# A scan and a mixture of experts in one kernel: softplus on another route, a gate on another engine, GpSimd's additions in another order, two loads in place of one, and a copy moved from ScalarE to VectorE

## The chip, the cores and the metric

The kernel runs on one core of a Trainium2 chip. The metric is the time of one execution on the device, in microseconds (us).

## What is computed

The input x is 4096 rows of 256. Both halves work on its layer norm, xn, and the output is their sum with x.

```python
xz = xn @ in_proj_w.T                 # 4096 x 1024, split into x_in and z
x_in = silu(causal_conv4(x_in) + conv_b)
dbc = x_in @ x_proj_w.T               # delta_in (512), B (16), C (16)
delta = softplus(delta_in @ dt_proj_w.T + dt_proj_b)
A = -exp(A_log)                       # 512 x 16
h = exp(delta * A) * h + delta * B * x_in     # one time step; h is 512 x 16
y = sum_states(h * C) + D * x_in
out = x + (y * silu(z)) @ out_proj_w.T + moe(xn)   # 8 experts, top 2, gelu, F = 1024
```

## The kernel before, in words

Time is cut into 16 chunks J of T = 256 rows. Inside a chunk there are 16 steps k: the channel tile c = k // 4 (4 tiles of 128 channels) and the quarter of the states q = k % 4 (4 states each). One step handles 128 x 1024 elements: ScalarE makes the four decays (`decay`, four Exp activations into PSUM tile `hs`), GpSimd makes the input term (`make_u`, dx times B into `u`, and then a small addition at the head of each row that carries the state in from the chunk before, `edge`), VectorE runs the scan over them in place in `hs`, saves the last column (`carry`) and multiplies by C into `prod`. GpSimd then folds `prod` from four states to two (`halve`) and to one (`quarter`), and TensorE adds the quarters up in PSUM tile `ysum` by multiplying with the identity (`sum_states`). `u`, `hs`, `prod` and `half` each have two buffers.

Two chunks make a group g of 32 steps kk; there are 8 groups, and groups 1 to 6 are one hardware loop. All engines run the same list of steps, each in its own order of instructions, and semaphores hold them together. On each engine the work of other kinds is hung on steps by hand, through the constants at the top. Between the steps of chunk J the projections of chunk J + 1 are prepared: the in-projection and the convolution at k = 1 to 4 (`X_AT`: `x_proj` on TensorE, `first_tap` on ScalarE, `later_taps` on VectorE), B and C at k = 7, the delta projection at `DELTA_AT`, softplus, dx = delta * x_in, the z projection at `Z_AT` and its silu at k = 15. All of them pass through one PSUM bank, `pj`, which is handed over by `pj_full` (TensorE has written it) and `pj_free` (it has been read). In groups 1 to 6 the 72 expert blocks also run, 12 to a group, at the steps `H_AT`: a transpose of 128 rows (`block_T`, one step ahead), the copy of the transpose from PSUM to `xsT` (`copy_xsT`), the first matmuls (`block_h`), gelu in two halves on ScalarE, each block between two table loads, the second matmuls (`block_y`) one step later, and a copy and a store two steps later. In the first group GpSimd also scatters rows (64 indirect DMAs, at steps 7 to 28), in the last it gathers them. There the folding is left out, and TensorE sums all four states of `prod`.

`skip_term` adds D * x_in to the sum in `ysum` and frees `ysum` for the next channel tile; `gate` multiplies by silu(z). `finish_delta` takes the larger of delta and its softplus, makes dx, makes the argument of the decay over the boundary between chunks (`a_first`, whose Exp is `first_decay`) and resets the first column of delta. SyncE issues nearly all transfers in one queue in program order, and waits in that order: B and C of the next chunk (`load_bc`, four quarters, each broadcast to 128 partitions), the rows xnT for the projections (`load_xnT`), and the experts' weights and rows (`block_loads`, `block_rows`), whose waits are on TensorE's h and on stores.

Of the kernel before, what the change touches and what calls it, by code (L numbers as in the profile page):

```python
# [28 lines left out]
ALU = mybir.AluOpType  # L29
# [6 lines left out]
P = 128  # L36
# [34 lines left out]
DELTA_AT = (9, 10)  # L71
Z_AT = (11, 12)
SOFTPLUS_AT = 12
DX_AT = 13
# [10 lines left out]
SP_CUT = 30.0  # L85
# [40 lines left out]
def mamba_moe_kernel(nc, x, in_wT, conv_w, conv_b, xp_w, bc_wT, dt_wT, dt_b, A_log, D_skip, out_wT,  # L126
                     gate_w, w1, w2, out):
    with ExitStack() as ctx:
# [90 lines left out]
        def hs_bank(J):  # L219
# [20 lines left out]
        first_arg, first_ready, decay_ready = sem("first_arg"), sem("first_ready"), sem("decay_ready")  # L240
# [9 lines left out]
        sp_min, sp_exp, sp_ln, delta_ready, dx_ready = (  # L250
            sem("sp_min"), sem("sp_exp"), sem("sp_ln"), sem("delta_ready"), sem("dx_ready"))
        z_ready = sem("z_ready")
        bc_stored = sem("bc_stored")
        bc_in = [sem(f"bc_in{q}") for q in range(NQ)]
# [28 lines left out]
        def _(sp):  # L283
# [22 lines left out]
            def load_bc(J, par, q):  # L306
# [8 lines left out]
                rows = bc_d[par:par + 1].rearrange("o (h s) t -> o h (s t)", h=2)  # L315
                nc.sync.dma_start(bc[:, :, SQ * q:SQ * q + SQ, :].rearrange("p h s t -> p h (s t)"),
                                  rows[:, :, SQ * q * T:SQ * (q + 1) * T].broadcast_to([P, 2, SQ * T])
                                  ).then_inc(bc_in[q], 16)
# [8 lines left out]
            for q in range(NQ):  # L327
                load_bc(0, 0, q)
# [40 lines left out]
            def body(g, first=False, last=False):  # L369
                blocks = not (first or last)  # L370
                for kk in range(GS):
                    ci, k = kk // STEPS, kk % STEPS
                    J = 2 * g + ci
                    if k == Z_AT[1] + 1 and not last:
                        sp.wait_ge(pj_full, pj_index(J, PJ_Z + 1) + 1)
                        load_xnT(J + 2)
                    if k == BC_AT + 1 and not (last and ci == 1):
                        store_bc(J + 1, 1 - ci)
                    if k > STEPS - NQ and not (last and ci == 1):
                        load_bc(J + 1, 1 - ci, k - 1 - (STEPS - NQ))  # L380
                    if k == 0 and not (first and ci == 0):
                        load_bc(J, ci, NQ - 1)
# [71 lines left out]
        def _(pool):  # L454
# [34 lines left out]
            def make_u(g, kk):  # L489
# [5 lines left out]
                if k == 0:  # L495
                    pool.wait_ge(dx_ready, J + 1)
                if c == 0:
                    pool.wait_ge(bc_in[q], 16 * (J + 1))
                wait(pool, scan_done, K - 1)
                at_zero = isinstance(J, int) and J == 0  # L500
                ins = nc.gpsimd.tensor_tensor(  # L501
                    u[:, kk % 2, 0:states * T].rearrange("p (s t) -> p s t", s=states),
                    dx[:, ci, c, :].unsqueeze(1).broadcast_to([P, states, T]),
                    bc[:, 0, SQ * q:SQ * q + states, :], ALU.mult)
                if at_zero:
                    ins.then_inc(u_done, 1)
                    return
                ins.then_inc(u_main, 1)
                if q == 0:
# [6 lines left out]
                    pool.wait_ge(edge_ready, CT * (J - 1) + c + 1)  # L516
                pool.wait_ge(u_main, K - STEPS + 1)
                if states < SQ:
                    pool.wait_ge(own_u, len([i for i in range(kk + 1) if shared_u(g, i)]))
                heads = u[:, kk % 2, :].rearrange("p (s t) -> p s t", s=SQ)[:, :, 0]  # L520
# [18 lines left out]
            def gate(g, ci, c):  # L539

                J = 2 * g + ci
                if c == 0:
                    pool.wait_ge(z_ready, J + 1)
                pool.wait_ge(y_skip, CT * J + c + 1)
                nc.gpsimd.tensor_tensor(gz[:, ci % 2, c, :], xin[:, ci % 2, c, :], gz[:, ci % 2, c, :],  # L545
                                        ALU.mult).then_inc(gated, 1)

            def body(g, first=False, last=False):
                for kk in range(GS):
                    before = (g, kk - 1) if kk > 0 else (g - 1, GS - 1)  # L550
                    folded = not ((last and kk > 0) or (first and kk - 1 < FOLD_FROM))
# [7 lines left out]
                    if last and kk == 0:  # L559
                        gate(g, -1, CT - 2)  # L560
                    if (first or last) and kk % 4 == 1 and not (first and kk in (1, GS - 3)):
                        gate(g, (kk - 5) // STEPS, (kk // 4 - 1) % CT)
# [19 lines left out]
            gate(GROUPS - 1, 1, CT - 1)  # L582
# [4 lines left out]
        def _(act):  # L587
# [22 lines left out]
            def first_decay(J):  # L610

                act.wait_ge(first_arg, J)
                wait(act, edge_ready, CT * (J - 1))
                nc.scalar.activation(a_first[:], a_first[:], ACT.Exp).then_inc(first_ready, 1)
# [32 lines left out]
            def softplus(J, par):  # L647
# [675 lines left out]
```

## Time and profile before

| what | value |
|---|---|
| median of 3 runs | 1516.08 us (1510.91 to 1518.23) |
| the profiled execution | 1512.13 us, of which the span from first to last instruction is 1510.3 us |
| TensorE busy | 1180.2 us, 78% of the span |
| VectorE busy | 1259.7 us, 83% |
| ScalarE busy | 954.5 us, 63% |
| GpSimd busy | 1240.5 us, 82% |
| mean granted TensorE clock | 0.897 of full speed |
| mean DMA rate | 155 GB/s |

The first scan starts at 72.67 us. The first group runs from there to 288.1 us, the six looped groups to 1300.1 us, the last group and the end to 1510.3 us. In the rows DVE is VectorE, ACT ScalarE, POOL GpSimd, PE TensorE's matmuls, PEld its weight loads, SP SyncE. An engine's idle time counts only where the engine is on the path that sets the end.

### The profile page before, as it was taken

To read this page: it belongs to the slowest core of one execution; us is meant where nothing else is said; L and a number is where in the kernel's file an instruction comes from. 1 tells how busy PE (TensorE), PEld (TensorE's weight loads), DVE (VectorE), ACT (ScalarE), POOL (GpSimd) and SP (SyncE) were. 2 spreads that over 40 slices of the span, in tenths; PEclk is the share of its full clock that TensorE was granted. 3 is DMA by queue.
4 is the path that set the end of the run, shared out by engine and by line. 5 is a ranking of instruction groups with operands and counts; after the bars stand their busy time and mean duration, and the time that the engine had idled before them with its cause. 6 is when DMAs were issued, how large, how long until landed. Compare 5 with 4: busy or idle time off the path is not lost.

```text
span 1510.3 us, 22959 instructions
## 1 busy us (share of the span) xinstructions
PE 1180.2 (78%) x6118; PEld 998.0 (66%) x6119; DVE 1259.7 (83%) x1398; ACT 954.5 (63%) x1737; POOL 1240.5 (82%) x1160
## 2 busy tenths in 40 slices
PE   5776466387997989797988979797989979656555
PEld 2664354376886878786877868777878868545343
DVE  5487975689888888789988888888898888798996
ACT  1532442477877787877877777777878777543421
POOL 3135776799998989899998999799998999876795
PEclk9986877699999999999998999898999999788776
DMA  9752511834545363635345363636355453523532
GB/s 316 269 203 91 181 56 60 321 108 151 172 134 185 110 213 93 221 109 190 122 149 188 120 189 104 206 122 195 120 150 170 134 178 117 184 85 120 158 112 76
DMA packets 104530, 233.41 MB, mean 155 GB/s; under 512 B 13921, under 2 KB 61537, under 8 KB 102113
## 3 DMA queue, kind: packets, MB, share of 16 engines
q1 hardware_dynamic: 92976, 211.37, 42.8%
q0 software_dynamic: 6144, 16.79, 3.5%
q10 hardware_dynamic: 5296, 3.79, 0.9%
q8 instruction: 66, 1.08, 0.3%
q14 instruction: 48, 0.39, 0.1%
HBM read 190.75 MB, written 41.16 MB: 154 GB/s over the span
## 4 chain that ended last, share of the span: by engine, by line
POOL 40%; PE 23%; DVE 14%; issue 11%; DMA 6%; ACT 2%; ACTq 1%; POOLq 1%; SPq 1%; DVEq 0%
POOL u L501 21%; POOL half L528 10%; DVE hs L986 6%; PE m L1181 5%; PE pj L1116 4%; DMA bc<-bc_d 4%; PE m L1194 4%; PE ysum L1152 4%; POOL quart L536 3%; PE pj L1133 2%; DVE prod L1002 2%; POOL gz L545 2%; DMA yrows_d<-xs 2%; POOL w1s L485 2%; PE pj L1105 2%
## 5 line engine op out<-in xcount | busy, mean ns | idle before, releaser
L501 POOL TENSOR_TENSOR u<-dx,bc 128x1024 f32<-128x1024 f32 (+1 forms) x256 | 596.4, 2330 | 112.2 <-DMA bc<-bc_d 39.2
L986 DVE TENSOR_TENSOR_SCAN hs<-hs,u 128x1024 f32<-128x1024 f32 x256 | 586.8, 2292 | 121.8 <-POOL u L521 76.8
L686 ACT ACTIVATE hs<-delta,a_neg 128x256 f32<-128x256 f32 x1024 | 426.1, 464 | 279.5 <-DVE prod L1002 278.3
L1181 PE MATMUL m<-xsT,w1s 128*128 128x128 f32 x2304 | 298.1, 293 | 93.2 <-ACT xsT L662 93.2
L1181 PEld LDWEIGHTS m<-xsT,w1s 128*128 128x128 f32 x2304 | 291.3, 207 | 108.1 <-issue 97.1
L1002 DVE TENSOR_TENSOR prod<-hs,bc 128x1024 f32<-128x1024 f32 x256 | 312.9, 1222 | 0.5
L1152 PE MATMUL ysum<-prod,ident 128*128 128x256 f32 x480 | 159.3, 494 | 142.9 <-DVE xin L917 91.8
L1194 PE MATMUL m<-w2s,hT 128*128 x1152 | 260.4, 379 | 0.0
L528 POOL TENSOR_TENSOR half<-prod 128x512 f32<-128x512 f32 x196 | 248.7, 1269 | 0.0
L1194 PEld LDWEIGHTS m<-w2s,hT 128*128 128x128 f32 x1152 | 217.2, 190 | 28.6
L1152 PEld LDWEIGHTS ysum<-prod,ident 128*128 128x128 f32 x480 | 115.6, 250 | 181.3 <-issue 98.5
L536 POOL TENSOR_TENSOR quart<-half 128x256 f32<-128x256 f32 x196 | 155.4, 793 | 21.4 <-POOL half L528 7.2
L675 ACT ACTIVATE hT<-m 128x512 f32<-128x512 f32 x144 | 84.7, 597 | 76.0 <-PE m L1181 75.3
L941 DVE SCALAR_TENSOR_TENSOR dx<-pj,cw,dx 128x256 f32<-128x256 f32 x192 | 92.6, 482 | 39.8 <-ACT dx L626 35.2
L1116 PE MATMUL pj<-xin,w_dt 128*128 128x256 f32 x512 | 118.5, 385 | 4.0 <-DVE delta L889 3.8
L1152 PE MATMUL ysum<-quart,ident 128*128 128x256 f32 x392 | 110.6, 385 | 10.2 <-DVE xin L917 5.4
L1116 PEld LDWEIGHTS pj<-xin,w_dt 128*128 128x128 f32 x512 | 97.4, 192 | 20.4 <-DVE delta L889 7.0
L756 ACT ACT_TABLE_LOAD x72 | 92.4, 1283 | 1.3
L760 ACT ACT_TABLE_LOAD x72 | 92.4, 1283 | 1.3
L476 POOL DMA_INDIRECT rows_d<-w2s,pos x64 | 63.4, 991 | 27.4 <-issue 18.7
L1152 PEld LDWEIGHTS ysum<-quart,ident 128*128 128x128 f32 x392 | 72.5, 193 | 19.7 <-POOL quart L536 11.1
L521 POOL TENSOR_TENSOR u<-u,edge 128x4 f32<-128x4 f32 x240 | 58.2, 242 | 32.4 <-DVE u L979 13.1
(123 smaller groups left out, 1260.0 us busy)
## 6 DMA issues: line engine op xcount, KB each, us to landing
w1s<-w SPq DMA_DIRECT2D x147, 512.0 KB, 4.1
bc<-bc_d SPq DMA_DIRECT2D x64, 1024.0 KB, 7.4
rows_d<-w1s SPq DMA_DIRECT2D x10, 1024.0 KB, 15.8
xs<-rows_d SPq DMA_DIRECT2D x74, 128.0 KB, 2.3
yrows_d<-xs SPq DMA_DIRECT2D x72, 128.0 KB, 4.2
w2s<-w SPq DMA_DIRECT2D x8, 1024.0 KB, 8.2
w2s<-x SPq DMA_DIRECT2D x8, 512.0 KB, 12.8
xnT_d<-w2s SPq DMA_DIRECT2D x16, 256.0 KB, 6.1
```

The source lines that it names most:

```text
L501: ins = nc.gpsimd.tensor_tensor(u[:, kk % 2, 0:states * T].rearrange("p (s t) -> p s t", s=states), dx[:, ci, c, :].unsqueeze(1).broadcast ...
L528: nc.gpsimd.tensor_tensor(half[:, kk % 2, :], prod[:, kk % 2, 0:SQ * T // 2], prod[:, kk % 2, SQ * T // 2:SQ * T], ALU.add).then_inc(half_ ...
L536: nc.gpsimd.tensor_tensor(quart[:, kk % 8, :], half[:, kk % 2, 0:T], half[:, kk % 2, T:2 * T], ALU.add).then_inc(quarter_done, 1)
L686: ins = nc.scalar.activation(hs[:, kk % 2, s * T:(s + 1) * T], delta[:, ci, c, :], ACT.Exp, scale=a_neg[:, c, SQ * q + s:SQ * q + s + 1])
L756: nc.scalar.preload_act_table_set("gelu_apprx_tanh_and_others")
L941: ins = nc.vector.scalar_tensor_tensor(out=xc[:, par, c, :], in0=pj[:, tap:tap + T], scalar=cw[:, c, tap:tap + 1], in1=xc[:, par, c, :], o ...
L986: nc.vector.tensor_tensor_scan(hs[:, kk % 2, :], hs[:, kk % 2, :], u[:, kk % 2, :], 0.0, ALU.mult, ALU.add).then_inc(scan_done, 1)
L1002: nc.vector.tensor_tensor(prod[:, kk % 2, :], hs[:, kk % 2, :], bc[:, 1, SQ * q:SQ * q + SQ, :].rearrange("p s t -> p (s t)"), ALU.mult).t ...
L1116: ins = nc.tensor.matmul(pj[:, T * j:T * j + T], w_dt[:, c, e0:e0 + P], xin[:, ci, c, :], start=(c == 0), stop=(c == CT - 1))
L1152: ins = nc.tensor.matmul(ysum[:, 0:T], ident[:], src, start=(q == 0 and j == 0), stop=(q == NQ - 1 and j == n - 1))
L1181: ins = nc.tensor.matmul(bank(m, hf)[:, P * f:P * f + P], w1s[:, hi % 3, kd, P * f:P * f + P], xsT[:, kd, :], start=(kd == 0), stop=(kd == ...
L1194: ins = nc.tensor.matmul(bank(m, "y")[:, 0:D], hT[:, f, :], w2s[:, bass.ds(e * (FT * D) + f * D, D)], start=(f == 0), stop=(f == FT - 1))
```

## The change

Softplus is computed as relu(v) + ln(1 + exp(-|v|)) in place of max(v, ln(1 + exp(min(v, 30)))). ScalarE now does it, pair of channel tiles by pair, straight on the PSUM bank `pj`, and VectorE adds the two parts (`add_log`), which is what frees `pj`. dx is made in two halves (`make_dx`). `a_first` is made by ScalarE alone, as an Exp with a per-partition scale. The steps of delta, softplus, dx and z move: delta at 8 and 10 (were 9 and 10), z at 13 and 14 (were 11 and 12).

The gate moves from GpSimd to VectorE, which now writes y into `ysum` in place and multiplies from there; TensorE's next sum waits for `gated` instead of `y_skip`.

GpSimd's order in a step becomes: edge (every fourth step), make_u, quarter of the step before last, the addition of the edge, halve of the last step. It was: make_u, edge, its addition, halve, quarter, and at every fourth step a gate.

A load of B and C of 1024 KB becomes two of 512 KB. That of B waits for `u_done` and is issued a step earlier than that of C, which waits for `mul_done` as before. `load_xnT` comes at k = 15 (was 13).

VectorE copies the transposed rows of an expert block to `xsT`, after the product of the step; ScalarE did so after its decays.

```diff
-DELTA_AT = (9, 10)
-Z_AT = (11, 12)
-SOFTPLUS_AT = 12
-DX_AT = 13
+DELTA_AT = (8, 10)
+SOFTPLUS_AT = (9, 12)
+DX_AT = (10, 13)
+FIRST_AT = 14
+Z_AT = (13, 14)
...
+                    if k >= STEPS - NQ and not (last and ci == 1):
+                        load_b(J + 1, 1 - ci, k - (STEPS - NQ))
+                    if k > STEPS - NQ and not (last and ci == 1):
+                        load_c(J + 1, 1 - ci, k - 1 - (STEPS - NQ))
...
                     if not (last and kk == GS - 1):
-                        make_u(g if kk < GS - 1 else g + 1, (kk + 1) % GS)
-                    if folded:
-                        halve(*before)
-                        quarter(*before)
-                    if not (first or last) and kk % 4 == 0:
-                        gate(g, (kk - 8) // STEPS, ((kk - 1) // 4 - 1) % CT)
...
+                        make_u(*ahead)
+                    if not ((last and kk > 1) or (first and kk - 2 < FOLD_FROM)):
+                        quarter(*((g, kk - 2) if kk > 1 else (g - 1, GS + kk - 2)))
+                    if not (last and kk == GS - 1):
+                        add_edge(*ahead)
+                    if not ((last and kk > 0) or (first and kk - 1 < FOLD_FROM)):
+                        halve(*((g, kk - 1) if kk > 0 else (g - 1, GS - 1)))
...
+            def softplus(J, par, pair):
+
+                act.wait_ge(pj_full, pj_ahead(J, PJ_DT + pair) + 1)
+                if pair == 0:
+                    wait(act, exp_done, STEPS * (J - 1))
+                for j in range(2):
+                    c = 2 * pair + j
+                    nc.scalar.activation(delta[:, par, c, :], pj[:, T * j:T * j + T], ACT.Relu, bias=dtb[:, c:c + 1])
+                for j in range(2):
+                    c = 2 * pair + j
+                    ins = nc.scalar.activation(pj[:, T * j:T * j + T], pj[:, T * j:T * j + T], ACT.Abs,
+                                               bias=dtb[:, c:c + 1])
+                ins.then_inc(sp_abs, 1)
+                act.wait_ge(sp_abs, 2 * J + pair + 1)
+                nc.scalar.activation(pj[:], pj[:], ACT.Exp, scale=-1.0).then_inc(sp_exp, 1)
+                act.wait_ge(sp_exp, 2 * J + pair + 1)
+                nc.scalar.activation(pj[:], pj[:], ACT.Ln, bias=1.0).then_inc(sp_log, 1)
...
+                for c in range(CT):
+                    ins = nc.scalar.activation(a_first[:, c, :], a_neg[:, c, :], ACT.Exp, scale=delta[:, par, c, 0:1])
+                ins.then_inc(first_ready, 1)
...
+            def add_log(J, ci, pair):
+
+                dve.wait_ge(sp_log, 2 * J + pair + 1)
+                part = delta[:, ci, 2 * pair:2 * pair + 2, :].rearrange("p c t -> p (c t)")
+                nc.vector.tensor_tensor(part, part, pj[:], ALU.add).then_inc(pj_free, 1)
+
+            def make_dx(J, ci, pair):
+
+                dve.wait_ge(pj_free, pj_ahead(J, PJ_DT + pair) + 1)
+                part = slice(2 * pair, 2 * pair + 2)
+                nc.vector.tensor_tensor(dx[:, ci, part, :], delta[:, ci, part, :], xin[:, ci, part, :], ALU.mult
+                                        ).then_inc(dx_ready, 1)
...
+                if c == 0:
+                    dve.wait_ge(z_ready, J + 1)
+                nc.vector.tensor_tensor(gz[:, ci % 2, c, :], ysum[:, 0:T], gz[:, ci % 2, c, :], ALU.mult
+                                        ).then_inc(gated, 1)
...
+            def copy_xsT(slot, m):
+
+                dve.wait_ge(xsT_full, slot + 1)
+                dve.wait_ge(h_full, 2 * slot + 2)
+                nc.vector.tensor_copy(xsT[:].rearrange("p k n -> p (k n)"), bank(m, "T")[:, 0:KD * P]
+                                      ).then_inc(xsT_ready, 1)
```

## Rows read from the trace of the kernel before

**Rows 1.** By stretch: length, busy PE, PEld, DVE, ACT, POOL, clock, DMA share, GB/s.

```profile
64.80:288.10 223.30, 130.22 (x531) 103.93 (x529) 170.58 (x201) 85.04 (x170) 143.06 (x130) 0.75 0.41 150
288.10:1300.10 1012.00, 887.05 (x5040) 776.40 (x5040) 877.28 (x889) 781.68 (x1392) 926.38 (x866) 0.95 0.49 156
1300.10:1510.30 210.20, 122.11 (x384) 91.50 (x384) 177.03 (x194) 66.85 (x144) 157.69 (x145) 0.75 0.38 116
```

**Rows 2.** Waits from 288 to 1300 us: us in total, times, longest.

```profile
ACT hs L686 <- DVE prod L1002: 100.8, 52, 3.1
PE m L1181 <- ACT xsT L662: 93.2, 24, 8.4
ACT hT L675 <- PE m L1181: 75.3, 73, 2.3
POOL u L501 <- DMA bc<-bc_d: 35.8, 10, 7.3
ACT dx L626 <- PE pj L1095: 27.8, 24, 1.9
DVE delta L889 <- PE pj L1116: 9.1, 24, 0.5
```

**Rows 3.** GpSimd in time order: start us, us; one step, then a stretched instruction.

```profile
643.24 2.36 POOL L501 TENSOR_TENSOR u<-dx,bc 128x1024 f32<-128x1024 f32 x1
645.67 0.20 POOL L521 TENSOR_TENSOR u<-u,edge 128x4 f32<-128x4 f32 x1
645.83 1.27 POOL L528 TENSOR_TENSOR half<-prod 128x512 f32<-128x512 f32 x1
647.25 0.73 POOL L536 TENSOR_TENSOR quart<-half 128x256 f32<-128x256 f32 x1 [0.16 <-POOL half L528]
647.93 2.36 POOL L501 TENSOR_TENSOR u<-dx,bc 128x1024 f32<-128x1024 f32 x1
...
702.30 1.59 POOL L536 TENSOR_TENSOR quart<-half 128x256 f32<-128x256 f32 x1
```

**Rows 4.** Groups by shape, whole kernel: busy us, mean ns, idle before them.

```profile
L545 POOL TENSOR_TENSOR gz<-xin,gz 128x256 f32<-128x256 f32 x64 | 46.5, 726 | 25.9 <-DVE xin L917 25.9
L626 ACT ACTIVATE dx<-pj,cb,cw 128x256 f32<-128x256 f32 x64 | 35.6, 557 | 74.5 <-PE pj L1095 65.5 <-PE pj L1089 9.0
L902 DVE TENSOR_TENSOR dx<-delta,xin 128x1024 f32<-128x1024 f32 x16 | 30.5, 1903 | 0.5
L900 DVE TENSOR_TENSOR delta<-delta,dx 128x1024 f32<-128x1024 f32 x16 | 29.8, 1860 | 2.2 <-ACT dx L651 2.2
L889 DVE TENSOR_SCALAR delta<-pj,dtb 128x256 f32<-128x256 f32 x64 | 28.0, 479 | 37.4 <-PE pj L1116 37.4
L662 ACT ACTIVATE xsT<-m 128x256 f32<-128x256 f32 x73 | 27.3, 374 | 0.1
L906 DVE TENSOR_TENSOR a_first<-a_neg,delta 128x64 f32<-128x64 f32 x15 | 20.4, 1363 | 0.0
L633 ACT ACT_TABLE_LOAD x16 | 20.5, 1283 | 0.3
L896 DVE TENSOR_SCALAR dx<-delta 128x1024 f32<-128x1024 f32 x16 | 19.4, 1215 | 0.6
L638 ACT ACTIVATE gz<-pj 128x512 f32<-128x512 f32 x32 | 18.9, 590 | 28.4 <-PE pj L1105 28.3
L953 DVE TENSOR_TENSOR xres<-pj,xres 128x512 f32<-128x512 f32 x16 | 10.9, 683 | 10.3 <-PE pj L1133 10.3
```

**Rows 5.** VectorE in time order before the first scan, idle time before in brackets.

```profile
53.70 0.88 DVE L889 TENSOR_SCALAR delta<-pj,dtb 128x256 f32<-128x256 f32 x2 [3.44 <-PE pj L1116]
58.39 0.88 DVE L889 TENSOR_SCALAR delta<-pj,dtb 128x256 f32<-128x256 f32 x2 [3.81 <-PE pj L1116]
```

**Rows 6.** Chain that ended last, at a boundary between chunks: start us, us.

```profile
702.58 4.27 DMA yrows_d<-xs
...
707.59 6.77 DMA bc<-bc_d
```

More of the change, by code:

```diff
@@ L376, in body @@
                         load_xnT(J + 2)
[L377 to L382, printed above, removed]
                     if k == 7:
@@ L494, in make_u @@
                 K = GS * g + kk
[L495 to L499, printed above, removed]
-                at_zero = isinstance(J, int) and J == 0
[L501 to L509, printed above, removed]
+                at_zero = isinstance(J, int) and J == 0
+                if q == 0 and not at_zero:
                     if c == 0:
@@ L878, in place @@
                                         ).then_inc(route_ready, 1)
-            def copy_delta(J, ci, pair):
-                dve.wait_ge(pj_full, pj_ahead(J, PJ_DT + pair) + 1)
-                if isinstance(J, int) and J == 0:
-                    dve.wait_ge(w_load, 16 * N_W)
-                for j in range(2):
-                    c = 2 * pair + j
-                    ins = nc.vector.tensor_scalar(delta[:, ci, c, :], pj[:, T * j:T * j + T], dtb[:, c:c + 1], None,
-                                                  ALU.add)
-                ins.then_inc(pj_free, 1)
@@ L959, in _ @@
                 later_taps(0, 0, c)
-            normalize(range(XN_POOL[1] + 2 * CT, NT))
+            normalize(range(XN_POOL[1] + 2 * CT, NT - 4))
             dve.wait_ge(a_exp, 1)
             nc.vector.tensor_scalar(a_neg[:], a_neg[:], -1.0, A_TOP, ALU.mult, ALU.min).then_inc(a_ready, 1)
-            copy_delta(0, 0, 0)
-            copy_delta(0, 0, 1)
-            cut(0, 0)
-            finish_delta(0, 0)
+            add_log(0, 0, 0)
+            make_dx(0, 0, 0)
+            normalize(range(NT - 4, NT))
+            add_log(0, 0, 1)
+            make_dx(0, 0, 1)
+            reset_first(0, 0)
             def body(g, first=False, last=False):
@@ L1010, in body @@
                         place()
+                    if blocks and kk + 1 in H_AT:
+                        copy_xsT(GM * (g - 1) + H_AT.index(kk + 1), H_AT.index(kk + 1))
+                    if kk == GS - 1 and not last:
+                        copy_xsT(GM * g, 0)
                     if blocks and kk % 4 == 3:
@@ L1016, in body @@
                         add_x(J - 1)
-                    if prep and k in DELTA_AT:
-                        copy_delta(J + 1, 1 - ci, DELTA_AT.index(k))
-                    if prep and k == DELTA_AT[1]:
-                        cut(J + 1, 1 - ci)
-                    if prep and k == DX_AT:
-                        finish_delta(J + 1, 1 - ci)
+                    if prep and k in SOFTPLUS_AT:
+                        add_log(J + 1, 1 - ci, SOFTPLUS_AT.index(k))
+                    if prep and k in DX_AT:
+                        make_dx(J + 1, 1 - ci, DX_AT.index(k))
+                    if prep and k == FIRST_AT:
+                        reset_first(J + 1, 1 - ci)
                     if last and kk >= 3:
@@ L1146, in sum_states @@
                 if q == 0:
-                    wait(pe, y_skip, 2 * CT * g + kk // NQ)
+                    wait(pe, gated, 2 * CT * g + kk // NQ)
                 n = 1 if folded else 4
```

137 lines of the change are left out of this document (66 added, 71 removed).

## The prediction

> **What bounds the kernel now.** I read the page's busy shares first: four engines lie between 63% and 83%, so no single one explains the span. Then I cut the span into stretches [rows 1]. The six looped groups hold 1012.0 of 1510.3 us, that is 12 chunks of 84.3 us. A chunk's busy time there is 926.4 / 12 = 77.2 us on GpSimd, 887.1 / 12 = 73.9 on TensorE, 877.3 / 12 = 73.1 on VectorE and 781.7 / 12 = 65.1 on ScalarE. GpSimd is the bound, and the period is 7.1 us above it.
>
> Third, the waits of that stretch [rows 2]. GpSimd idles 35.8 us for the load of B and C, 3.0 a chunk. TensorE idles 93.2 us for `xsT`, 7.8 a chunk. ScalarE waits for TensorE's h 75.3 us and for its in-projections 27.8, together 8.6 a chunk, and for VectorE's product 100.8, or 8.4, and only this last one is slack. Without the load's wait the chunk would take 81.3 us, 4.1 above its busiest engine: that is what the coupling by two buffers costs.
>
> Fourth, GpSimd instruction by instruction [rows 3]: a step is 647.93 - 643.24 = 4.69 us, 16 steps 75.0, and almost nothing in it is idle but the gaps between dependent instructions.
>
> Fifth, the chain at the boundary of chunks [rows 6]: SyncE waits for a store to land (4.27 us), only then does the second quarter of B and C start, and it takes 6.77 us. GpSimd has nothing to multiply meanwhile.
>
> In the first and last groups (223.3 and 210.2 us from the first `make_u`) no engine is near full: TensorE is busy 130.2 and 122.1, VectorE 170.6 and 177.0, GpSimd 143.1 and 157.7 [rows 1]. There order of instructions bounds. VectorE's `copy_delta` waited 37.4 us in all [rows 4], 9.1 of it in the loop [rows 2] and 3.44 + 3.81 ahead of the first scan [rows 5], so 21.0 in these two groups, three places of some 7 us. The code says why: delta is projected at k = 9, behind a `sum_states` that waits for that step's `skip_term`, and VectorE asks for it in the same step.
>
> **The change part by part, for a looped chunk.**
>
> *GpSimd.* Four gates go: 4 x 0.726 = 2.9 us [rows 4]; start to start a little less, so 2.8. The new order puts another instruction between those that depend on each other. Today u to its addition is 2.43 us for an instruction of 2.36, and halve to quarter 1.42 for one of 1.27 [rows 3]; closing both gives 0.22 a step, 3.5 a chunk. Some halves in the trace start their quarter sooner, so I take 3.2 (ends: 1.5 and 3.5). The price, `u_done` coming later by a quarter (0.73), is hidden: VectorE's scan of that step has a whole step of slack to the halve that needs its product. The edge now goes ahead of `make_u` and, once a chunk, waits there for `first_ready`; if that is late, u is late with it.
>
> *Contention.* GpSimd's quarter beside `finish_delta` took 1.59 us where 0.73 is normal [rows 3]; an addition of the edge beside it was stretched by as much. In return VectorE's 1024-wide instructions took 1.86 and 1.90 [rows 4] where 512 wide with one operand in PSUM took 0.68, twice which is 1.37. `add_log` has one operand in PSUM, `make_dx` has both in SBUF and stays exposed. I count 1.0 us a chunk for GpSimd (ends: 0 and 1.7).
>
> The Trainium skill, "SBUF — State Buffer", section "SBUF: two separate sides", says that VectorE with two SBUF inputs and GpSimd take one port pair as an exclusive lock, so that the later one blocks for the whole instruction. The trace agrees, with 1.59 us against 0.73 for the quarter. By that rule `make_dx` would still cost GpSimd up to its length, and the saving would be nearer the low end.
>
> *Loads.* B's quarter no longer waits for the product, and it is issued ahead of the block loads of its step, so the second quarter leaves SyncE before the wait on the store [rows 6]. The 3.0 us a chunk go (ends: 1.5, if C's quarter, still behind that wait, then holds up VectorE's product; and 3.0). Bytes are the same, 64 issues more. `load_xnT` at k = 15 has two steps, some 9 us, until k = 1.
>
> GpSimd alone so comes to 84.3 - 2.8 - 3.2 - 1.0 - 3.0 = 74.3 us a chunk if all its other idle time stays.
>
> *VectorE.* Gone: 4 x 0.479 + 1.215 + 1.860 + 1.903 + 1.363 = 8.3 us [rows 4]. Added: two `add_log` at 0.683 (the 512-wide sum with `pj`), two `make_dx` at half of 1.903, four gates and six `xsT` copies at 0.479 (nearest for both: `copy_delta`, 256 wide from PSUM to SBUF). That is 1.4 + 1.9 + 1.9 + 2.9 = 8.1 us. VectorE stays at 73 us. What is queued behind its new wait on the transpose is the next scan. The wait should be empty: TensorE makes the transpose at the start of the step, as soon as the gelu before is done, and ScalarE needs a table load and four decays after that gelu before the next scan can start anyway. `make_dx` at k = 10 and 13 spreads what stood together at k = 13.
>
> *ScalarE.* Gone: six copies at 0.374 = 2.2. Added: eight Relu or Abs. The trace has neither; bounds are 0.374 (a plain copy of the same width) and 0.557 (with per-partition scale and bias [rows 4]), and overlapped as neighbours are, I take 0.45, near the upper: 3.6. Exp and Ln of 512 take 4 x 0.590 where two of 1024 took some 2 x 1.02 (from 0.374 at 256 and 0.590 at 512, 0.216 for each 256): 0.3. Four small Exps for one, at 0.16 to 0.37: 0.7. Net +2.4, 67.5 us a chunk. On top come its waits for TensorE. Those for h should shrink, since `xsT` no longer waits behind decays, silu and table loads on ScalarE: TensorE's 7.8 us and part of ScalarE's 6.3 come free.
>
> The Trainium skill, "ScalarE: Activation LUTs", section "Rules for kernel authors", says to do relu, max and add on VectorE, not on ScalarE. The trace shows why the size is small in fp32 from PSUM: 0.479 us on VectorE against at most 0.557 on ScalarE. By the page the move is a loss, eight times 0.08 us a chunk or less, unless ScalarE is the engine that binds; that is the first rival.
>
> *TensorE.* The work stays, 73.9 us; delta moves into k = 8, which also holds a `block_y`, and z into 13 and 14.
>
> *Sum of the loop.* The four engines then stand at 74.3, 73.9, 73.0 and 67.5 plus waits. Coupling cost 4.1 us above the busiest; with four so close I take 4.2: 78.5 us a chunk, 5.8 less, 12 x 5.8 = 70 us.
>
> **Ends.** In the first and last groups the 21.0 us of `copy_delta`'s wait go, less some 2. Added: (a) ahead of the first scan each pair now holds `pj` over four 256-wide and two 512-wide activations and an `add_log`, some 2.9 + 0.7 us, where `copy_delta` took 0.88 for the pair; part is hidden, 3 us. (b) z at 13 sits behind the sum that waits for the gate, on a cold TensorE, and ScalarE waits there ahead of its decays and `first_decay`: 1.5 us at three places, net of `finish_delta`, which goes: 4.5. (c) Sixteen or so gates at 0.479 on VectorE, half of them on its path: 3.5. So -19 + 11 = -8 us.
>
> Total 70 + 8 = 78 us. The profiled execution took 1512.13 us, its span 1510.3; it gives 1434. The median of the three runs is 0.3% above it, 1516.1, which gives 1438. I say 1436.
>
> **Rivals.**
>
> *ScalarE or TensorE takes over as the bound.* If ScalarE's 8.6 us of waits for TensorE stay whole beside 67.5 and some 1.5 for delta and z, it needs 77.6 before any coupling; with 4.1 that is 81.7 a chunk, 2.6 less than now: 31 us, with the ends 39, so 1475. For it: 75.3 us of waiting for h. Against it: 93.2 us of TensorE waiting for exactly the copy that moves.
>
> *All of it comes through.* VectorE's evened-out steps and TensorE's freed waits let the chunk fall to 76 us: 12 x 8.3 + 8 = 108, so 1408; at 74.3, 1387.
>
> *Slower: the wait of GpSimd's edge and VectorE's reset for `first_decay`.* Place: k = 14 of every chunk. ScalarE has to do z's copy, behind TensorE's z, then `first_decay`; until then neither u of the next chunk nor VectorE goes on. If ScalarE comes there a full step late, some 4.7 us, GpSimd's and VectorE's savings are spent; with the C quarter also late by 1.5 it decides. The point is 5.8 + 8 / 12 = 6.5 us of lateness a chunk; at 8 the time is 1516 + 18 = 1534. Against: ScalarE has 8.4 us a chunk of real slack today.
>
> *The same softplus costs table loads.* If Relu or Abs were not in the loaded set, two pairs with two loads of 1.283 us each [rows 4] would add 5 us to ScalarE a chunk: about 1500. The copies and Identity run under every set here without one.
>
> **How the numbers follow.** The forecast (1415 to 1457) 0.50; ScalarE or TensorE as bound (1457 to 1500) 0.21; all through (1385 to 1415) 0.18; below that 0.02; within 0.5% of now, 1508.5 to 1523.7, which is about what a measurement of this kernel can tell from no change, 0.03; slower 0.06. The range that holds 8 in 10 takes the forecast, the upper case and most of the lower: 1388 to 1482. Faster 0.91, same 0.03, slower 0.06.
>
> **What would show it.** GpSimd's step near 4.5 us; no gate on it; its wait for B gone or below 10 us, perhaps with a wait of VectorE's product for C in its place. Step k = 13 no longer the longest of the second half of a chunk. TensorE's wait for `xsT` far below 93 us. VectorE busy about as before. `add_log` without the 7 us waits at k = 9 of the first and last groups. I am wrong if VectorE now waits for ScalarE at k = 14, if chunks stay above 82 us, or if `xsT` copies wait for TensorE.

## The result and the profile after

The changed kernel takes 1506.26 us (median of 20 runs, 1496.98 to 1514.92); the kernel before took 1516.53 in the same comparison (20 runs, 1510.91 to 1521.0). The ratio is 0.9929, with a 95% interval of 0.9914 to 0.9945: 10 us faster, where 78 had been forecast. The sign was right; the time lies above the range of 1388 to 1482.

The page of the changed kernel (span 1505.9 us): busy shares, and the shares of the chain that ended last (the work followed back from the last instruction, at each step to what released it; "issue" is time in which an engine waited for nothing that the profile shows). Behind it the chain of the kernel before.

```profile
PE 1187.8 (79%) x6118; PEld 1002.8 (67%) x6119; DVE 1252.4 (83%) x1472; ACT 994.7 (66%) x1869; POOL 1163.6 (77%) x1096
PE 36%; DVE 23%; ACT 14%; issue 12%; DMA 6%; POOL 5%; ACTq 1%; SPq 1%; DVEq 0%; POOLq 0%
```

```profile
POOL 40%; PE 23%; DVE 14%; issue 11%; DMA 6%; ACT 2%; ACTq 1%; POOLq 1%; SPq 1%; DVEq 0%
```

GpSimd lost its 77 us of work, and the chain all but left it: 5% of it, where it was 40%. So the forecast part of the change happened. The same three stretches as in [rows 1] show that the loop did not get shorter for it (columns as there; the first stretch starts at the first scan):

```profile
78.57:285.95 207.38, 129.19 (x479) 102.03 (x479) 168.99 (x200) 87.03 (x187) 134.04 (x122) 0.76 0.37 131
285.95:1299.98 1014.03, 887.99 (x5040) 775.18 (x5039) 871.62 (x960) 807.01 (x1476) 865.71 (x818) 0.97 0.48 157
1299.98:1505.90 205.92, 118.89 (x384) 89.64 (x384) 177.04 (x199) 69.31 (x155) 145.81 (x136) 0.75 0.37 116
```

The looped groups take 1014.0 us (1012.0 before). Divided by 12, TensorE now stands at 74.0 us a chunk, VectorE at 72.6, GpSimd at 72.1, ScalarE at 67.3, and the period at 84.5: it is 10.5 us above the busiest engine, where it was 7.1. What was won lies in the first and last groups.

The waits of the loop, 288 to 1300 us (us in total, times, longest), to be laid beside [rows 2]:

```profile
POOL u L528 <- DVE hs L1004: 74.6, 74, 3.3
PE m L1203 <- DVE xsT L949: 55.2, 23, 3.0
DVE hs L1004 <- ACT hs L703: 45.2, 12, 4.0
POOL edge L521 <- ACT a_first L625: 42.7, 12, 3.6
DVE delta L914 <- ACT a_first L625: 22.4, 12, 1.9
POOL u L528 <- issue: 20.9, 5, 4.8
DVE dx L956 <- ACT dx L638: 20.4, 16, 4.9
PE pj L1117 <- DMA xnT<-xnT_d: 18.7, 10, 8.0
DVE hs L1004 <- POOL u L545: 18.4, 8, 4.0
DVE delta L901 <- ACT pj L675: 14.6, 24, 0.6
POOL u L528 <- DMA bc<-bc_d: 4.2, 1, 4.2
```

GpSimd now waits 74.6 us for VectorE's scan (1.8 before), so it is no longer what others wait for. VectorE's own waits in the kernel before, and GpSimd's under issue, were these:

```profile
DVE hs L986 <- POOL u L521: 57.9, 31, 8.1
DVE hs L986 <- ACT hs L686: 35.7, 22, 3.3
DVE dx L941 <- ACT dx L626: 18.6, 9, 2.9
POOL u L501 <- issue: 10.6, 2, 5.7
```

With the 9.1 for delta in [rows 2] VectorE's come to 121 us, against 129 after (the five DVE rows above, 4.1 for C, 3.6 for the transpose). GpSimd's share of it fell from 57.9 to 18.4, ScalarE's rose from 54.3 to 102.6. VectorE's busy time hardly changed (877.3 and 871.6), and busy time, waits and some 13 us of gaps make up the loop's length in both. That is the accounting of the loop: the waits changed owners.

### The profile page after: what moved, and what is told of

It is laid out like the page before. It is cut to its first block, busy times and chain, and to the rows that moved or that the text cites. A ratio compares the mean times of both kernels' runs of the same rounds, so it can differ in the third digit from the quotient of the medians.

```text
span 1505.9 us, 23603 instructions
## 1 busy us (share of the span) xinstructions
PE 1187.8 (79%) x6118; PEld 1002.8 (67%) x6119; DVE 1252.4 (83%) x1472; ACT 994.7 (66%) x1869; POOL 1163.6 (77%) x1096
## 4 chain that ended last, share of the span: by engine, by line
PE 36%; DVE 23%; ACT 14%; issue 12%; DMA 6%; POOL 5%; ACTq 1%; SPq 1%; DVEq 0%; POOLq 0%
PE m L1203 14%; DVE hs L1004 11%; PE m L1216 5%; ACT hs L703 5%; DMA xnT<-xnT_d 4%; PE pj L1155 4%; PE pj L1138 4%; PE ysum L1174 4%; ACT L775 3%; DVE prod L1020 3%; POOL u L528 2%; DVE dx L956 2%; DVE w1s L939 2%; PE pj L1146 2%; PE pj L1127 2%
## 5 line engine op out<-in xcount | busy, mean ns | idle before, releaser
L1203 PE MATMUL m<-xsT,w1s 128*128 128x128 f32 x2304 | 292.9, 289 | 58.8 <-DVE xsT L949 58.7
L1203 PEld LDWEIGHTS m<-xsT,w1s 128*128 128x128 f32 x2304 | 284.7, 204 | 74.7 <-issue 44.0
L1216 PE MATMUL m<-w2s,hT 128*128 x1152 | 265.5, 384 | 0.0
L1216 PEld LDWEIGHTS m<-w2s,hT 128*128 128x128 f32 x1152 | 220.9, 193 | 30.2
L638 ACT ACTIVATE dx<-pj,cb,cw 128x256 f32<-128x256 f32 x64 | 35.7, 558 | 99.7 <-PE pj L1117 90.6
L1117 PE MATMUL pj<-xnT,w_in 128*128 128x259 f32 x240 | 70.0, 416 | 34.1 <-DMA xnT<-xnT_d 18.7
```

The lines of the kernel that those rows point to most:

```text
L1203: ins = nc.tensor.matmul(bank(m, hf)[:, P * f:P * f + P], w1s[:, hi % 3, kd, P * f:P * f + P], xsT[:, kd, :], start=(kd == 0), stop=(kd == ...
L1216: ins = nc.tensor.matmul(bank(m, "y")[:, 0:D], hT[:, f, :], w2s[:, bass.ds(e * (FT * D) + f * D, D)], start=(f == 0), stop=(f == FT - 1))
```

## The experiments

All ratios are to the kernel before, measured alongside (its medians there lay between 1516.1 and 1518.8 us), with the 95% interval in brackets. Differences in us are taken between medians and are good to some 4 us. The first four ask which part took the gain: the new softplus with its steps, `xsT`'s copy, or the order of loads.

**1. The copy alone.** The kernel before, with `copy_xsT` on VectorE at the places that the change gives it.

```
 # VectorE, behind the scan's product of step kk
+if blocks and kk + 1 in H_AT: copy_xsT(...)
+if kk == GS - 1 and not last: copy_xsT(GM * g, 0)
```

> The kernel before with one part of the change: VectorE copies xsT. Theory 1 (the new softplus route took back what the other parts gained): the copy takes TensorE's 93 us of waiting for xsT down and is worth 5 to 20 us. Theory 2 (TensorE's and ScalarE's chain bounded already, GpSimd did not): the same sign, 10 to 25 us, since it is just that chain which it shortens. A third, that VectorE's added 0.41 us at six steps a chunk costs as much as it gives: within 5 us of before.

1536.06 us, 1.0130 [1.0105, 1.0156]. Alone this part costs 20 us, which none of the three theories had.

**2. All but the copy.** The changed kernel, with `copy_xsT` on ScalarE as before.

> The changed kernel with the xsT copy back on ScalarE. If the copy's move helps, this is slower than the changed kernel by 10 to 25 us (1515 to 1530 us), as ScalarE then has its 2.2 us a chunk of copies back on top of the new softplus. If VectorE's in-order place costs what it gives: 1500 to 1510.

1496.52 us, 0.9862 [0.9838, 0.9885]: 10 us faster than the whole change, and below both ranges expected.

**3. All but softplus.** The changed kernel with the old softplus, its steps, z's and `first_decay`'s; gate, order, loads and copy stay changed. As `load_xnT`'s step follows `Z_AT`, it goes back to k = 13 too.

> The changed kernel with the softplus, its steps and the z steps as before; gate, GpSimd's order, the split loads and the xsT copy stay. Theory 1: the loop falls to 78 to 80 us a chunk, 1440 to 1465 us in all. Theory 2: GpSimd's saving is not on the path, the loop stays above 82 us a chunk and the time between 1485 and 1510.

1523.16 us, 1.0033 [1.0016, 1.0049]. The new softplus route, with its steps, did not take the gain: the kernel is 17 us faster with it. Both theories had expected at most 1510. Not all of the 17 us need be softplus: in this version VectorE itself waits 17.0 us under issue in the loop, at the first scan of a group (0.2 in the changed kernel); 13 comes back to this.

**4. `load_xnT` first.** The changed kernel, with that load issued ahead of the loads of B and C of its step.

```
+if k == Z_AT[1] + 1 and not last: ... load_xnT(J + 2)
 if k == 0 and not (first and ci == 0): load_c(J, ci, NQ - 1)
 ...
-if k == Z_AT[1] + 1 and not last: ... load_xnT(J + 2)
```

> The changed kernel with the load of xnT ahead of the loads of B and C in its step. Theory 3 (TensorE's x projection waits for xnT because it is queued behind B and C; 1.6 us a chunk on the path): 10 to 20 us faster than the changed kernel. Theories 1 and 2: less than 5 us, since TensorE's wait moves to xsT or to the release of pj.

1503.09 us, 0.9903 [0.9881, 0.9924]: 3 us, and the interval overlaps that of the change, so by itself this is not told from nothing.

So the copy costs. Why can be read in one step of the changed kernel. VectorE, then TensorE (start us, us, and in brackets the idle time before it):

```profile
654.72 1.22 DVE L1020 TENSOR_TENSOR prod<-hs,bc 128x1024 f32<-128x1024 f32 x1
655.86 0.41 DVE L949 COPY xsT<-m 128x256 f32<-128x256 f32 x1
656.33 3.84 PE L1203 MATMUL m<-xsT,w1s 128*128 128x128 f32 x32 [1.88 <-DVE xsT L949]
```

The transpose is there, but VectorE copies it only behind its scan and its product; TensorE stands still for 1.88 us, then has h, the gelu and the table load for the next decays behind it. The next experiment moves the copy by one instruction, with two others that take one wait each.

**5. The copy early.** The changed kernel; VectorE copies `xsT` between the copy of the carry and the product.

```
 nc.vector.tensor_copy(carry[...], ...).then_inc(carry_saved, 1)
+if blocks and kk + 1 in H_AT: copy_xsT(...)
+if kk == GS - 1 and not last: copy_xsT(GM * g, 0)
 ...
 nc.vector.tensor_tensor(prod[...], ...)
-if blocks and kk + 1 in H_AT: copy_xsT(...)
-if kk == GS - 1 and not last: copy_xsT(GM * g, 0)
```

> The changed kernel with VectorE's xsT copy between carry and product instead of after the product, 1.2 us sooner; the same instructions. Theory A: the copy costs by being on VectorE at all, 2.4 us a chunk, so no more than 5 us change. Theory B: it costs because it comes 1 us later for TensorE than ScalarE's did, so most of the 10 us that separate the changed kernel from the one with ScalarE's copy come back: 1493 to 1500.

1486.17 us, 0.9803 [0.9779, 0.9827]: 20 us faster than the change (at most 13 had been expected), with the same instructions on the same engines. The same place in its profile:

```profile
650.15 0.42 DVE L949 COPY xsT<-m 128x256 f32<-128x256 f32 x1
650.63 3.84 PE L1203 MATMUL m<-xsT,w1s 128*128 128x128 f32 x32 [0.85 <-DVE xsT L949]
```

TensorE's wait is 0.85 us here, 31.6 in the loop for 55.2, and VectorE's for the decays fell from 45.2 to 29.5. What costs is the copy's lateness for TensorE, not that it stands on VectorE.

**6. `first_decay` one step sooner.** The changed kernel; at k = 14 ScalarE's `first_decay` stood behind z's copy.

```
+if k == FIRST_AT - 1: first_decay(J + 1, 1 - ci)
 if k in Z_AT: copy_z(J + 1, 1 - ci, Z_AT.index(k))
-if k == FIRST_AT: first_decay(J + 1, 1 - ci)
```

> The changed kernel with first_decay on ScalarE at k = 13, ahead of the z copy, instead of at k = 14 behind it. Theory A (VectorE's own instructions and its waits for ScalarE make the period): VectorE's 22.4 us and GpSimd's 42.7 us of waiting for a_first go, 10 to 22 us faster than the changed kernel, 1484 to 1496. Theory B (TensorE's chain from h to h sets the period): TensorE is not released sooner by it, so less than 5 us.

1492.28 us, 0.9833 [0.9806, 0.9859]: 14 us. The place in the changed kernel, once in every chunk:

```profile
457.33 0.57 ACT L650 ACTIVATE gz<-pj 128x512 f32<-128x512 f32 x1
457.81 0.89 ACT L625 ACTIVATE a_first<-a_neg,delta 128x16 f32<-128x16 f32 x4
458.77 0.06 DVE L914 MEMSET delta<- 128x4 f32 x1 [1.88 <-ACT a_first L625]
458.88 0.22 POOL L521 TENSOR_TENSOR edge<-a_first,carry 128x16 f32<-128x16 f32 x1 [3.57 <-ACT a_first L625]
```

GpSimd's edge stands still for 3.57 us and VectorE's reset for 1.88. Both waits are gone with the move, and GpSimd's wait under issue falls from 20.9 to 5.4 us with them; no run separates the two. By the profiles only 5 of the 14 us lie in the loop (1014.0 to 1008.6 us from scan to scan); the rest lies in the first and last groups, where the steps at k = 14 had become long (figures below). In the loop, in place of these waits, VectorE's wait for the first tap of the convolution rose from 20.4 to 46.3 us, behind TensorE's for `xnT` (18.7 to 27.0): that comes up again below.

**7. The gate back on GpSimd,** behind the halve, all else as changed.

> The changed kernel with the gate back on GpSimd, after halve; GpSimd's new order stays. Theory A: VectorE loses 0.43 us at four steps a chunk and GpSimd has idle time for it: 10 to 20 us faster than the changed kernel. Rival, GpSimd is still on the path: slower by 10 to 30 us. Theory B: within 5 us.

1528.57 us, 1.0071 [1.0047, 1.0096]: 22 us slower than the change, as the rival had it (GpSimd still on the path). GpSimd's wait booked as issue rose from 20.9 to 43.6 us (five times, up to 10.3).

**8. Four together:** `xsT` on ScalarE, `first_decay` at 13, `xnT` first, the gate on GpSimd. **9. The same with the gate on VectorE.**

> ScalarE copies xsT, first_decay at k = 13, the gate on GpSimd, xnT's load ahead of B and C. Theory A: the gains of the single edits (10 + 15 + 15 + 3) add up for the most part: 1455 to 1475. Theory B: only the copy's 10 us and part of the rest: 1485 to 1495.

> The changed kernel with three parts put elsewhere: ScalarE copies xsT again, first_decay stands at step 13 ahead of z's copy, and xnT's load is issued ahead of B's and C's; the gate's product stays on VectorE. Against the changed kernel the three alone gave 10, 14 and 3 us. Theory S (they take away different waits): 1475 to 1485 us. Theory C (one wait goes and the next engine is late instead): above 1488. The version of these with the gate on GpSimd took 1467 us; if the gate on GpSimd lengthens GpSimd's stall at the head of a group here too, this one is 10 to 25 us faster than that, 1445 to 1460.

1467.35 us, 0.9677 [0.965, 0.9704], and 1466.81 us, 0.9686 [0.9664, 0.9708]. So the gate's move, 22 us in the changed kernel, is worth nothing that can be told here, where I had expected 10 to 25; the second version lies below the 1475 of the theory that the three parts take away different waits. The issue wait of 29.5 us with the gate on GpSimd and 5.4 without is paid out of other idle time.

**10. The three moves on the changed kernel:** `xsT` early on VectorE (5), `first_decay` at 13 (6), `xnT` first (4).

> As the version with xsT on ScalarE, but VectorE copies xsT, between the carry's multiplication and the scan's product, early. Early on VectorE alone gave 20 us against the changed kernel where ScalarE's copy gave 10. Theory L (lateness of the copy is its whole cost, and VectorE's own 0.4 us a copy is nearly free): 5 to 12 us faster than the version with ScalarE's copy. Theory V (once the waits for ScalarE are gone VectorE is the bound, and two copies a chunk lengthen it): 5 to 12 us slower than that version, as 24 to 32 copies of 0.41 us are 10 to 13 us.

1441.25 us, 0.9502 [0.9483, 0.9521]: the best version by far, 65 us faster than the change and 26 faster than with ScalarE's copy. I had expected 5 to 12 (and two copies a chunk in the sum, where there are six). The instructions are those of the changed kernel; first the loop, then VectorE's waits in it:

```profile
282.70:1248.35 965.65, 873.68 (x5035) 761.34 (x5033) 873.38 (x960) 803.75 (x1476) 869.02 (x819) 0.99 0.51 164
```

```profile
DVE hs L1004 <- ACT hs L703: 36.5, 25, 2.5
DVE dx L956 <- ACT dx L638: 14.2, 17, 2.0
DVE delta L901 <- ACT pj L675: 13.4, 24, 0.6
DVE hs L1004 <- POOL u L545: 1.2, 2, 0.6
```

VectorE is as busy (873.4 us), but its waits are 79 us in place of 129 (beside these rows 10.0 for the transpose and 3.9 for C, a sum and issue), and the loop is 48 us shorter: 80.5 a chunk. TensorE's matmuls also take less, 873.7 us for 888.0, at a granted clock of 0.99 for 0.97; how much of the gain is cause and how much effect of that is not separated.

**11, 12. Why more than the sum?** Alone the moves gave 20, 14 and 3. Two versions leave one out: 11 leaves `xnT`'s load behind, 12 leaves the copy late.

> The changed kernel with xsT's copy early and first_decay at step 13; xnT's load stays behind B's and C's. Alone these two gave 20 and 14 us, xnT's load 3; all three gave 65. Theory P (a third wait, TensorE's for xnT at the start of a chunk, takes over once the other two are gone; it rose to 27.0 us in the loop with first_decay moved): 1453 to 1468 us, with TensorE's wait for xnT at 20 us or more. Theory Q (the two together free the loop, xnT's load is worth 3 everywhere): 1442 to 1447.

> The changed kernel with first_decay at 13 and xnT's load first; VectorE's copy of xsT stays late. Theory P: xnT's load is worth more here than the 3 us it gave alone, so 1475 to 1485 us, and the late copy costs the rest, 35 to 45 us against the version with all three. Theory Q: 1487 to 1491.

| moved | us | ratio | loop, us |
|---|---|---|---|
| nothing (the change) | 1506.3 | 0.9929 | 1014.0 |
| `xnT` first | 1503.1 | 0.9903 | 1010.1 |
| `first_decay` at 13 | 1492.3 | 0.9833 | 1008.6 |
| copy early | 1486.2 | 0.9803 | 991.8 |
| copy early, `first_decay` at 13 | 1470.0 | 0.9691 | 993.4 |
| `first_decay` at 13, `xnT` first | 1469.2 | 0.9664 | 984.6 |
| all three | 1441.3 | 0.9502 | 965.6 |

The last column is the length of the six looped groups in the one profiled execution, from scan to scan. The two new ratios have intervals of [0.9664, 0.9719] and [0.963, 0.9697]. 11 came 2 us above the range of theory P. The load is worth 3 us by itself, 23 beside `first_decay`'s move, 29 with both; the early copy 20, 22 and 28 (with both others; 25 by the ratios). The early copy with `xnT` first alone was not run. The version without the load's move shows the wait that ends last then:

```profile
DVE dx L956 <- ACT dx L638: 47.0, 32, 4.8
PE pj L1117 <- DMA xnT<-xnT_d: 25.6, 9, 8.0
```

TensorE's x_proj at k = 1 waits 25.6 us for `xnT`, ScalarE's first tap waits for x_proj, and VectorE for that, 47.0 us (14.2 in the version with all three). While `first_decay` held the loop up at k = 14, the load had that time too, and moving it brought little: that is my reading of these waits. The version that leaves the copy late came out 6 us below the lower bound of what was expected, so the late copy costs 25 to 28 us there and not 35 or more.

**13. Softplus again, on the best version:** early copy and `xnT` first, with the old softplus and its steps.

> The version with VectorE's copy early, first_decay and xnT's load moved (1441 us), but with the softplus, the steps and first_decay of the kernel before. In the changed kernel the new softplus and its steps gave 17 us. Theory D (the parts unlock each other: each engine's lateness hid what the others gained): the new softplus, rid of its own wait at step 14, is worth 30 to 50 us here, so 1470 to 1490 us. Theory A (they add up: 17 us, and 14 for the wait at step 14): 1465 to 1475.

1505.84 us, 0.9911 [0.9886, 0.9936]. The new softplus and its steps, with `first_decay` at 13, are worth 65 us here, where softplus and steps gave 17 in the changed kernel. The time is outside both ranges; that the parts add up (17 and 14 us) is refuted. But a part of it is another wait, which neither theory had: with the old softplus VectorE stands still under issue at the first scan of four groups (one of them below), 24.7 us in the loop, which is 40 us longer than that of the best version.

```profile
DVE hs L999 <- issue: 24.7, 4, 6.4
```

```profile
462.81 2.30 DVE L999 TENSOR_TENSOR_SCAN hs<-hs,u 128x1024 f32<-128x1024 f32 x1 [6.38 <-issue]
```

It stands where VectorE branches back in its own loop over groups. VectorE's loop was never written out, so how much of the 65 us (and of the 17) belongs to softplus itself is open.

**14. GpSimd's part alone:** the kernel before with only the new order and the split loads. **15. The copy alone, early,** on the kernel before.

> The kernel before with GpSimd's order and the split loads alone: softplus, z, the gate's product and xsT's copy stay as before. The prediction booked 4.2 us a chunk for these two on GpSimd (order 3.2, contention 1.0) and 3.0 for the loads. Theory G (GpSimd is what the loop waits for): 50 us or more faster than before. Theory W (GpSimd's saving is spent on the stall of its loop's branch and on waits for ScalarE): 0 to 20 us faster.

> The kernel before with VectorE's copy of xsT put early, between the carry's copy and the scan's product; late it made this kernel 20 us slower. Theory L (only its lateness for TensorE costs): 2 us slower to 8 us faster than the kernel before. Theory V (VectorE's time costs too, 0.41 us and a delay of GpSimd's and ScalarE's turns at each copy): 5 to 15 us slower than before.

14 takes 1522.27 us, 1.0032 [1.0012, 1.0051]: not faster at all, and not even within the 0 to 20 us of theory W. In its loop GpSimd's additions hold VectorE up 31.8 us (57.9 before), but the first tap on ScalarE 35.1 (18.6), the decays 43.1 (35.7), and GpSimd's issue is 37.1 us (10.6):

```profile
POOL u L530 <- DVE hs L1014: 59.0, 63, 3.6
POOL u L530 <- issue: 37.1, 5, 9.0
DVE hs L1014 <- POOL u L547: 31.8, 7, 7.9
```

GpSimd waits 59.0 us for VectorE's scan, so it was relieved; 26.1 us of VectorE's waits for it went, and 23.9 us of waits for ScalarE came. This version was not run with GpSimd's loop written out, so how much the stall at the branch took of it is not shown. 15 takes 1519.5, 1.0011 [0.999, 1.0032]: early, the copy costs the kernel before nothing that can be told, where late it cost 20 us.

**16 to 18. The loop's branch.** GpSimd waits in "issue" once a group, at the first `make_u` behind the branch back of its loop over groups (in the kernel before the waits table has two of the five under issue). I wrote that loop out, in the kernel before, in the changed one, and in the best:

```
-with pool.Fori(1, GROUPS - 1) as g:
+for g in range(1, GROUPS - 1):
```

> The kernel before, with GpSimd's loop over groups written out, so that GpSimd never branches back; nothing else. In the profile before GpSimd's first make_u of a group of chunks starts 5 to 6 us after it could, five or six times (the chain shows 6.00, 5.67, 6.00, 5.32, 6.15 us of issue). Theory J (GpSimd pays some us for each jump back, and in the kernel before it is on the path): 15 to 28 us faster than the kernel before, and no issue time of several us on GpSimd. Theory T (those us are the wait for B, or other engines are then equally late): within 5 us of the kernel before.

> The changed kernel with GpSimd's loop over groups written out. Its profile shows five such stalls, of 2.2 to 4.8 us, 20.9 us in all. Theory J: 10 to 20 us faster than the changed kernel (ratio to the kernel before 0.980 to 0.987). Theory T: within 4 us of the changed kernel, as VectorE waits for ScalarE at that place anyway.

> The version of 1441 us with GpSimd's loop over groups written out. The stall at the head of a group was worth 13 us in the changed kernel and 8 in the kernel before. If it is still on the path: 1425 to 1434 us. If VectorE's waits for ScalarE and TensorE fill it: 1438 to 1444.

1507.78 us, 0.995 [0.9927, 0.9974]; 1492.72, 0.986 [0.9836, 0.9885]; 1444.12, 0.95 [0.9472, 0.9527]. The stall is real and worth 8 us in the kernel before (the theories had 15 to 28, or under 5) and 13.5 in the changed one (10 by the ratios), which is against the theory that other waits cover it. In the best version the stalls were 5.4 us in all already, and writing the loop out changes nothing. The instruction behind the branch in the changed kernel, GpSimd, at the shortest of the five stalls:

```profile
465.77 2.37 POOL L528 TENSOR_TENSOR u<-dx,bc 128x1024 f32<-128x1024 f32 x1 [2.22 <-issue]
```

## Why the prediction was wrong

**What held.** The work of each engine came out as added up: 72.1 us a chunk of busy time on GpSimd, 72.6 on VectorE (73 forecast), 67.3 on ScalarE (67.5), 74.0 on TensorE (73.9). GpSimd's step is 4.4 to 4.6 us, near the 4.5 forecast, with no gap between instructions that depend on each other, as this step of 4.37 shows:

```profile
664.76 2.35 POOL L528 TENSOR_TENSOR u<-dx,bc 128x1024 f32<-128x1024 f32 x1
667.07 0.72 POOL L560 TENSOR_TENSOR quart<-half 128x256 f32<-128x256 f32 x1
667.76 0.20 POOL L545 TENSOR_TENSOR u<-u,edge 128x4 f32<-128x4 f32 x1
667.91 1.26 POOL L552 TENSOR_TENSOR half<-prod 128x512 f32<-128x512 f32 x1
669.13 2.35 POOL L528 TENSOR_TENSOR u<-dx,bc 128x1024 f32<-128x1024 f32 x1
```

Relu and Abs on ScalarE took 0.456 and 0.436 us, for 0.45 forecast. The prices taken from neighbours were a little high for VectorE (gate and copy at 0.479, measured 0.424 and 0.415), which cost nothing in the sum.

**The ends** were forecast at -8 us. From the first scan on, the first group went from 215.5 to 207.4 and the last from 210.2 to 205.9, -12.4; the first scan itself came 5.9 later (3 + some forecast; it moves by several us between kernels that are alike up to there). That is -6.5. The three steps where `copy_delta` waited fell from 10.6, 11.9 and 11.9 us to 4.8, 6.4 and 5.8. But at k = 14 two steps rose from 4.3 and 5.5 to 9.8 and 11.7, for `first_decay`; with it at step 13 they are 6.7 and 6.1.

**The step that failed** is the one that turned engines into a period: "Coupling cost 4.1 us above the busiest; with four so close I take 4.2". It made 70 us out of the loop, which gave -2. The 4.1 us were no cost of two buffers that stays what it is. They were the remainder of a sum for GpSimd; read for VectorE, the period of 84.3 us before was 73 us of work, 10 of waits and 1 of gaps, and 5.3 of those waits were for ScalarE or TensorE ((35.7 + 18.6 + 9.1) / 12) and not for GpSimd. By this account relief on GpSimd could take the other 4.8, less than the 5.8 forecast. It took 3.3 of them, and waits for ScalarE gave 4.0 back. The best version bears the account out: there VectorE waits 1.2 us for GpSimd in the whole loop in place of 57.9, and a chunk is 3.9 us shorter than before. Experiment 14 points the same way: GpSimd's order and loads alone, booked at 7.2 us a chunk, give nothing, though the stall at the branch has a part in that.

**Three lateness terms that the sum had at nothing.**

First, the copy of `xsT`. "The wait should be empty" was the right answer to the wrong question: VectorE hardly waits for the transpose (3.6 us), but TensorE waits for VectorE, 55.2 us. I had asked what the copy queues ahead of, not what it queues behind. Behind the product it is 1.2 us later than it need be, and that was worth 20 us in the changed kernel (experiment 5) and 17 in the kernel before (1 against 15).

Second, `first_decay` at k = 14. It was the place of the rival on the slower side, priced at 4.7 us if ScalarE came a step late. It came 3.57 us late for GpSimd and 1.88 for VectorE, in each looped chunk, and later still at two places in the first and last groups. "ScalarE has 8.4 us a chunk of real slack" did not help: that slack lies at other steps. Moving one call took 14 us off, 16 beside the early copy and 34 beside `xnT`'s move.

Third, `load_xnT`. Its two steps "some 9 us, until k = 1" were not enough. Its place follows `Z_AT`: from k = 13 it went to k = 15, and there behind the loads of B and C. The chain in the changed kernel at a chunk's start:

```profile
703.42 4.63 DMA yrows_d<-xs
...
710.37 0.76 SPq L334
711.39 7.56 DMA xnT<-xnT_d
718.99 1.15 PE pj L1117 x4
```

It is issued behind four others and behind the wait of SyncE's queue on a store (4.63 us) that the prediction had seen, and then takes 7.56 us itself. The prediction counted that wait against C and not against `xnT`.

**The wait for B.** It was booked at 3.0 us a chunk. It did fall, from 35.8 us to 4.2, but 20.9 us now stand under issue at the branch (10.6 before). In the kernel before with GpSimd's loop written out, B's wait is 46.2 us, the sum of the two:

```profile
POOL u L501 <- DMA bc<-bc_d: 46.2, 13, 6.9
```

So stall and load ran side by side: where the one went, the other was waited for. Taken together the two fell from 46.4 to 25.1 us in the changed kernel, 21 us in place of the 36 booked.

**The rivals.** "ScalarE or TensorE takes over" (1475) is nearest: waits for ScalarE did take over, but through three late instructions and not through its 67.3 us of work. With these three put right the change gives 1441.25 us, near the forecast, but not by its split: from the profile, the loop is 46 us shorter than before (80.5 a chunk, where 78.5 was forecast), and the two ends 27, less 8 for the later first scan, so 19, where 8 were forecast. So even there the term for coupling was too small by 2 us a chunk, and the ends made up a part of it by luck. Table loads for Relu and Abs did not come; the counts of table loads are as before.

What stays open: why the stall at GpSimd's branch is 2 to 5 us in the changed kernel, up to 10 with the gate on GpSimd, and about 1 once `first_decay` stands at 13 (with the gate on VectorE); what VectorE's like stall has to do with softplus; and what sets the waits that are left. In the best version a chunk of 80.5 us is 7.7 above its busiest engine, of which VectorE's waits are 6.6 and its gaps 1.1.

## What to carry to other kernels

Where four engines stand within some per cent of each other, don't add up the busiest engine and a constant. Take an engine without slack (here VectorE), write its period as work plus waits by owner, and let a change take only the waits whose owner it relieves; here that account fits, though it does not say which waits take over. For each instruction that is moved, ask whose result it holds back in its new place, one instruction sooner and later: here moves past one product, one call and two transfers were worth 65 us together, and 3 to 20 apart, so a part that gives nothing alone may still be needed. And look at the first instruction behind each engine's branch: a stall there can be taken for the worth of the part that was changed.

## What the runs showed of the hardware

- GpSimd pays at the branch of its hardware loop: 2.2 to 4.8 us at the first instruction behind it in the changed kernel, five times, 7.8 to 10.3 in one variant (7), 6.7 to 9.0 in another (14), 1 in others; none with the loop written out, for 13.5 us. VectorE shows the like at the first scan of a group, 5.3 to 6.4 us, in the two versions with the old softplus beside the rest of the change (3 and 13); that it is the branch there too is not tested.
- `make_dx`, 512 wide, both operands in SBUF, takes 0.69 us ahead of the first scan and 1.37 to 1.75 in the loop, beside GpSimd. Its instructions (shortest, median and longest, ns):

```profile
L907 DVE TENSOR_TENSOR dx<-delta,xin x32: 691/1546/2947, 57.9 to 1384.3; 128x512 f32<-128x512 f32 x32
```

And one of them in time order, with GpSimd beside it:

```profile
699.47 2.36 POOL L528 TENSOR_TENSOR u<-dx,bc 128x1024 f32<-128x1024 f32 x1 [0.79 <-DVE hs L1004]
700.66 1.72 DVE L907 TENSOR_TENSOR dx<-delta,xin 128x512 f32<-128x512 f32 x1
701.79 1.18 POOL L560 TENSOR_TENSOR quart<-half 128x256 f32<-128x256 f32 x1
```

It began 1.17 us ahead of the end of GpSimd's u (701.83) and ended 0.55 behind it; GpSimd's quarter, begun as u ended, took 1.18 for its usual 0.72. It is as if VectorE stood still until u was done, and then the quarter until VectorE was. The Trainium skill, "SBUF — State Buffer", section "SBUF: two separate sides", says just this: the one that starts first holds the shared port pair for its whole instruction and the other blocks. The trace agrees with it.

- Relu and Abs of 256 columns from PSUM with a bias took 0.456 and 0.436 us each on ScalarE, no more than the 0.479 of VectorE's `copy_delta` of that width before, with no table load between them and Exp or Ln.
